# First W2 block in the place of a left operand, and other orders at the changes of stage, in a two-stage kernel (time mixing, then experts with a seven-product scheme)

**Trace summary.** One profiled execution on the slowest core, in us unless ns is written; L12 is line 12 of the kernel. 1 busy time (PEld: TensorE's weight loads), 2 busy tenths in 40 slices (PEclk: granted clock), 3 DMA queues, 4 the chain that ended last, 5 costly groups with the idle time before them and its releaser, 6 DMA issues.

```text
span 3072.6 us, 35691 instructions
## 1 busy us (share of the span) xinstructions
PE 2807.4 (91%) x12876; PEld 2348.9 (76%) x12876; DVE 2228.7 (73%) x2549; ACT 1358.4 (44%) x1939; POOL 1380.2 (45%) x952
## 2 busy tenths in 40 slices
PE   3677754999999999999899999999999999999998
PEld 2576753788878888888788888887888888877886
DVE  7999847877667776676577766775777666657775
ACT  5787722444444434444444344444443344434332
POOL 5988812335452253355433433456333333345333
PEclk9666656999999999999999999999999999999999
DMA  4454231456655546466645474566454644454445
GB/s 165 164 180 174 113 117 55 137 171 230 238 186 173 171 132 170 152 221 215 223 160 183 127 189 151 202 226 226 164 185 137 168 153 154 154 182 160 153 153 112
DMA packets 251324, 516.68 MB, mean 168 GB/s; under 512 B 16528, under 2 KB 82064, under 8 KB 251152
## 3 DMA queue, kind: packets, MB, share of 16 engines
q1 hardware_dynamic: 237184, 480.32, 45.3%
q0 software_dynamic: 13968, 34.08, 5.1%
HBM read 324.56 MB, written 189.79 MB: 167 GB/s over the span
## 4 chain that ended last, share of the span: by engine, by line
PE 76%; DMA 3%; DVE 3%; POOL 2%; issue 1%; ACT 0%; SPq 0%; DVEq 0%; POOLq 0%; ACTq 0%
PE bank L1822 25%; PE bank L1823 25%; PE bank L1824 25%; PE bank L1815 1%; DMA x_ring<-x_rows 1%; DMA raw<-in_L_ffn_W_dram 1%; DMA h_lo<-h_rows 1%; POOL ta L1193 1%; DMA b<-in_L_ffn_W_dram 1%; DVE over L1429 0%; DVE counts L1480 0%; DVE x_lo L1429 0%; POOL hs L1167 0%; POOL hs L1169 0%; DMA x_rows<-z_rows,index 0%
## 5 line engine op out<-in xcount | busy, mean ns | idle before, releaser
L1822 PE MATMUL bank<-v_hi,h_hi 128*128 128x512 f32 x1792 | 705.9, 394 | 28.2 <-DVE v_lo L1429 10.4
L1822 PE MATMUL bank<-x_hi,w_hi 128*128 128x512 f32 x1792 | 700.8, 391 | 5.0 <-DVE x_lo L1429 3.3
L1824 PE MATMUL bank<-v_hi,h_lo 128*128 128x512 f32 x1792 | 701.5, 391 | 0.0
L1823 PE MATMUL bank<-v_lo,h_hi 128*128 128x512 f32 x1792 | 701.4, 391 | 0.0
L1823 PE MATMUL bank<-x_lo,w_hi 128*128 128x512 f32 x1792 | 698.4, 390 | 0.0
L1824 PE MATMUL bank<-x_hi,w_lo 128*128 128x512 f32 x1792 | 698.3, 390 | 0.0
L1429 DVE TENSOR_TENSOR h_lo<-h_lo,h_hi 128x1024 fp32r<-128x1024 f32 x224 | 318.7, 1423 | 255.9 <-ACT h_hi L1256 255.9
L1256 ACT CAST h_hi<-h_lo 128x1024 fp32r<-128x1024 f32 x224 | 235.4, 1051 | 514.8 <-DMA h_lo<-h_rows 509.0
L1822 PEld LDWEIGHTS bank<-v_hi,h_hi 128*128 128x128 f32 x1792 | 339.1, 189 | 101.2 <-issue 31.4
L1822 PEld LDWEIGHTS bank<-x_hi,w_hi 128*128 128x128 f32 x1792 | 337.2, 188 | 76.3 <-ACT w_hi L1244 5.4
L1824 PEld LDWEIGHTS bank<-v_hi,h_lo 128*128 128x128 f32 x1792 | 338.9, 189 | 71.3
(11 more groups left out here) (195 smaller groups left out, 4064.2 us busy)
## 6 DMA issues: line engine op xcount, KB each, us to landing
h_lo<-h_rows SPq DMA_DIRECT2D x224, 512.0 KB, 4.1
raw<-in_L_ffn_W_dram SPq DMA_DIRECT2D x64, 1024.0 KB, 5.5
h_rows<-hs SPq DMA_DIRECT2D x64, 1024.0 KB, 4.4
b<-in_L_ffn_W_dram SPq DMA_DIRECT2D x128, 512.0 KB, 6.0
h_rows<-hp SPq DMA_DIRECT2D x64, 768.0 KB, 3.4
x_ring<-x_rows SPq DMA_DIRECT2D x84, 256.0 KB, 5.9
x_sb<-in_x_dram SPq DMA_DIRECT2D x32, 512.0 KB, 5.4
v_sb<-in_ctx_dram SPq DMA_DIRECT2D x32, 512.0 KB, 9.7
```

Of the source, the lines that this page charges most:

```text
L1822: nc.tensor.matmul(out, lh, rh, start=first, stop=False, skip_group_check=True)
L1823: nc.tensor.matmul(out, lh, rl, start=False, stop=False, skip_group_check=True)
L1824: return nc.tensor.matmul(out, ll, rh, start=False, stop=stop, skip_group_check=True)
```

**Old kernel.**

| what | value |
|---|---|
| median of 3 runs | 3075.72 us (3071.35 to 3077.89) |
| profiled execution | 3074.36 us |
| its span, first to last instruction | 3072.6 us |
| mean granted clock of PE | 0.94 of 2.4 GHz |
| PE busy | 2807.4 us (91%) |
| DVE busy | 2228.7 us (73%) |
| ACT busy | 1358.4 us (44%) |
| POOL busy | 1380.2 us (45%) |
| chain that ended last | PE 76% of the span, DMA 3%, DVE 3%, POOL 2% |

**Reference program.**

```python
def step(carry, kv_t):                       # time mixing, per batch row and channel
    aa, bb, pp = carry
    kt, vt = kv_t
    ww = u + kt
    q = jnp.maximum(pp, ww)
    y_t = (exp(pp - q) * aa + exp(ww - q) * vt) / (exp(pp - q) * bb + exp(ww - q))
    ...
x = x + wkv(time_decay, time_first, layernorm(x), ctx_2048)        # (8, 512, 1024)
# experts: N = 4096 tokens, D = 1024, E = 4, H = 4096, capacity 1024
z = layernorm(x).reshape(N, D)
logits = z @ Wg + bg
top_vals, top_idx = top_k(logits, 2)
probs = softmax over the two kept logits
for i in range(E):
    score = where(token has expert i among its two, probs[:, i], -inf)
    sel_p, sel_idx = top_k(score, capacity)
    h = gelu(z[sel_idx] @ W1[i])
    out = out.at[sel_idx].add(h @ W2[i] * p)
return x + out
```

**Modification.**

1. Tail of time mixing: batch 6 is transposed through two banks of `ps_dn`; DVE copies its halves 0 to 3, ACT 4 to 7, and `seed` of the last batch stands behind two copies on ACT and no longer behind eight. On PE all four halves 0 to 3 come ahead of the first `route`.
2. First pair: blocks are built in the order X0 to X6; the difference in `x2a` is made after the last sum; POOL makes the sums of tiles 1, 2 and 3, one sum at a time over the tiles, and DVE those of tile 0 alone.
3. The first b11 of each expert is loaded into `b11_first`, which lies where `x_ops[0]`'s high part was, and so waits for step 0 of the last pair and not for step 4; its DMAs stand ahead of `load_h` 1 on SP. The first `split_v` stands ahead of the first `gelu` of the last pair on ACT, and ahead of `combine` 1 on DVE.
4. POOL makes tb ahead of the last pair's `h_sums`, and SP's `spill_sums` of that pair moves from half 1 to half 4.
5. The very last product of expert 3 is computed bank by bank: 12 matmuls for each token tile instead of 6 for all tiles and 6 again.

```diff
...
             reciprocal(B - 1, CC - 1)
-            copy_z_t(B - 2, 0)
-            copy_z_t(B - 2, 1)
             factor(B - 1, CC - 1)
-            for i in range(2, CC):
-                copy_z_t(B - 2, i)
+            copy_late(B - 2, 4)
+            copy_late(B - 2, 5)
             seed(OUT, B - 1)
+            copy_late(B - 2, 6)
+            copy_late(B - 2, 7)
             normalise(B - 1, 0)
...
             residual(B - 1, 0, 2)
+            copy_late(B - 2, 0)
             residual(B - 1, 0, 3)
+            copy_late(B - 2, 1)
             output_stats(B - 1, 0)
+            copy_late(B - 2, 2)
+            copy_late(B - 2, 3)
...
+        x0_stack = ExitStack()
+        b11_first = sb("b11_first", [P, GP, HALF], F32, x0_stack)
+        x0_stack.close()
         x_ops = [x_op(k, ctx) for k in range(4)]
...
                 if p == PAIRS - 1:
-                    for ml, which in ((1, ()), (2, (0, 1)), (3, (2, 3))):
+                    sp.wait_ge(p1_mm, STEPS * n + 1)
+                    load_w2(e, 0, 0)
+                    for ml, which in ((1, ()), (2, (1,)), (3, (2, 3))):
                         sp.wait_ge(p1_mm, STEPS * n + 2 * ml)
                         load_h(e, ml)
...
-                if ml == 1:
-                    spill_sums(e, PAIRS - 1)
                 if ml >= 1 and ml + 3 < HALVES:
...
                     load_h(e, ml + 3)
+                if ml == 4:
+                    spill_sums(e, PAIRS - 1)
...
-            first_x_sums(1)
-            first_x_sums(3)
+            for k in range(4):
+                for t in range(1, HT):
+                    first_x_sum(t, k)
...
                     if p == PAIRS - 1:
                         t_sums(e, 0, 0)
+                        t_sums(e, 0, 1)
                     h_sums(e, p)
...
                 if not more:
                     split_h(e, 0)
+                    act.wait_ge(w_lo_done, STEPS * (n + 1))
+                    split_v(e, 0)
                 gelu(n, 0)
...
                 gelu(n, 2)
                 next_w(5)
-                if not more:
-                    split_v(e, 0)
                 gelu(n, 3)
...
-                        for kk in ((0, 1), (2,), (3,), (4,), (6,), (5,), ())[k]:
+                        for kk in ((0, 1), (2,), (3,), (4,), (5,), (6,), ())[k]:
...
+                if (e, g, i) == (E - 1, GROUPS - 1, STEPS - 1):
+                    if q == 0:
+                        return
+                    for t in range(HT):
+                        out = bank[(i % 2) * 4 + t]
+                        wait_evac(pe, e, g, i - 2, t)
+                        for r in range(4):
+                            ring = ml - 1 + r // 2
+                            last = product(out[:], [h[:, r % 2, t * P:(t + 1) * P] for h in h_slot[ring % 4]],
+                                           [v[:, r % 2] for v in v_slot[ring % 3]], False, r == 3)
+                        last.then_inc(y_mm, 1)
+                    return
...
```

More of the change, by code:

```diff
@@ L140, in z_buffer, with late_bank, on_dve, wait_late @@
             return ek[:, (B - 1) % 2] if b == B - 1 else z_sb[:]
-        def last_bank(i):
-            return ps_dn[:, i // 2 % 2, i % 2]
+        def late_bank(b, i):
+            return ps_dn[:, i // 2 % 2 if b == B - 1 else 0, i % 2]
+        def on_dve(b, i):
+            return i < 4 if b == B - 2 else i % 2 == 1
+        late_at = {}
+        late = [(b, i) for b in (B - 2, B - 1) for i in range(CC)]
+        for key in late:
+            late_at[key] = sum(1 for other in late[:late.index(key) + 1] if on_dve(*other) == on_dve(*key))
+        def wait_late(engine, b, i):
+            if on_dve(b, i):
+                engine.wait_ge(zt_copied_dve, late_at[b, i])
+            else:
+                engine.wait_ge(zt_copied, CC * (B - 2) + late_at[b, i])
         block = ctx.enter_context(nc.Block())
@@ L627, in route_last @@
                 last.then_inc(lg_done, 1)
[L629 to L632, removed]
+            for i in range(4):
+                transpose_late(B - 2, i)
+            route_late(B - 2, 0)
             for t in range(TT):
                 transpose_y(B - 1, 1, t)
[L635 to L643, removed]
-            transpose_last(1)
+            transpose_late(B - 2, 4)
+            transpose_late(B - 2, 5)
+            route_late(B - 2, 1)
+            transpose_late(B - 2, 6)
+            transpose_late(B - 2, 7)
+            route_late(B - 2, 2)
+            route_late(B - 2, 3)
+            transpose_late(B - 1, 0)
+            transpose_late(B - 1, 1)
             for t in range(TT):
                 if t + 1 < TT:
-                    transpose_last(2 * t + 2)
-                    transpose_last(2 * t + 3)
-                route_last(t)
+                    transpose_late(B - 1, 2 * t + 2)
+                    transpose_late(B - 1, 2 * t + 3)
+                route_late(B - 1, t)
 def feed_forward(nc, w1, w2, z_dram, out_rows, logits, ident, h_dram, xt_dram):
@@ L930, in wait_w_source, with v_source @@
                 engine.wait_ge(w1_in[n % 2], 16 * (n // 2 + 1))
-        def v_source(i):
-            return {0: b11, 1: ta, 2: tb, 3: b22, 4: b12, 5: b21, 6: ta}[i]
+        def v_source(g, i):
+            return {0: b11 if g else b11_first, 1: ta, 2: tb, 3: b22, 4: b12, 5: b21, 6: ta}[i]
         def wait_v_source(engine, e, g, i, q):
@@ L958, in load_w2 @@
                 j, c = ((0, 0), (0, 1), (1, 1), (1, 0))[which]
+                target = b11_first if (g, which) == (0, 0) else b_raw[which]
                 for q in range(2):
-                    sp.dma_start(b_raw[which][:, 2 * q:2 * q + 2],
+                    sp.dma_start(target[:, 2 * q:2 * q + 2],
                                  w2_v[e, g, j, c, :, 2 * q:2 * q + 2]).then_inc(w2_in[which][q], 16)
@@ L1177, in t_sums @@
                 last = STEPS * pair_of(e, PAIRS - 1)
-                out, left, right = ((ta, b12, b11), (tb, b22, ta), (b12, b22, b12), (ta, b21, tb))[which]
+                out, left, right = ((ta, b12, b11 if g else b11_first), (tb, b22, ta), (b12, b22, b12), (ta, b21, tb))[which]
                 if which == 0 and g:
@@ L1246, in split_x @@
             def split_x(e, k, t):
-                if e == 0 and k == 5:
+                if e == 0 and k == 6:
                     act.wait_ge(x_t_done, BLOCKS)
@@ L1692, in pair @@
                     read_lists(p // 2)
+                if not more:
+                    split_v(e, 0)
                 combine(e, p, 1)
```

125 lines of the change are left out of this document (61 added, 64 removed).

**Outcome.** The kernel now needs 1.7% less time.

The changed kernel takes 3024.6 us (median of four runs, 3017.6 to 3029.2), the kernel before, on the same chip, 3076.8 (3071.4 to 3080.4): ratio 0.983, 95% interval 0.981 to 0.985, 52 us less. Predicted were 3025. Five more runs of it, timed later beside the last experiments, gave 3024.7 (3019.1 to 3032.2).

What follows compares the result with a forecast made beforehand. PE was taken to bound the kernel from 541 us on, so only its waits could be gained. 38 + 6.5 + 4.7 + 1.4 = 50.6 us off the profiled 3074.4 gave 3024, as median 3025; range 3014 to 3046.

Steps and rivals of the forecast that it cites:

- four changes of stage: From stage one to stage two: both PE waits and their slow matmuls go; 38 us gained, bounds 20 to 40.
- tail of time mixing: End of time mixing: y transposes start earlier and `seed` follows its input; 6.5 us gained, ends 1.9 and 9.
- first pair: Expert 0's start: PE's waits for DVE's sums and the last X block shrink; 4.7 us gained, bounds -0.9 to 6.3.
- last product: Kernel's end: banks ready 2.7 apart let POOL issue the last scatter earlier; 1.4 us gained, bounds 0 and 1.4.
- b11 late: Changes of stage: b11's load lands 3 us later, PE stalls at step 6; 17 us lost, 3042; chance 0.15.
- b11 not earlier: Changes of stage: the queue, not step 0, bounds b11's load; PE still waits for it, 11 us, 3035; chance 0.06.
- new second wait: Changes of stage: tb, h or DVE's subtractions come 3 us late; 22 us lost, 3046; chance 0.06.
- the second wait: Change of stage: PE idle (5.04 us in expert 0) for an h block that SP loads only after `spill_sums`; it goes.
- rival for "slower": Changes of stage: `h_sums` after tb hold ACT's third evacuation and the casts behind it; 3082 or more; chance 0.02.
- what is late next is the second pair's first `w_lo`, about 0.5: Second pair of expert 0: after the X block's release, this DVE result holds PE, costing about 0.5 us.
- 1.1 + 3.4 + 1.5 - 0.8: Pair 0: wait for sums gone 1.1, X block wait 3.4, slow matmuls gone 1.5, less 0.8 of wait that stays.
- the prediction's sentence on the clock: Before pair 0's first step: unbroken transposes would lift PE's clock earlier, up to 1.6 us more gained.

**Why the prediction came out.**

| term | predicted | measured |
|---|---|---|
| four changes of stage | 38 (lost 40, new stalls 2) | 38.5 (lost 40.1, new stalls 1.6) |
| tail of time mixing | 6.5 | 7.9 on average, 5.6 to 12.5 |
| first pair | 4.7 | 1.5 on average |
| last product | 1.4 | 1.2 to 1.5 in most runs, 0 in others |
| sum | 50.6 | some 49, medians 52 |

*Changes of stage: right, step by step.* The load landed where the row of the same size at the same place said, so the rivals *b11 late* and *b11 not earlier* fell, and with no wait at half 4 or 5 the *new second wait*; step 6 waited 0.4 on average where 0.5 were put in, and that wait is the split ahead of `combine` 1, since it goes when the two are exchanged. The Trainium skill ("TensorE: Matmul & The Clock Gate", Part 2) says that PE is the only engine that reorders its instructions; the exchange agrees. Half 1 had its product without a wait. One statement was wrong without a price: tb ahead of the sums was counted as part of what removes the second wait, and it removes nothing while `spill_sums` stands at half 4. With `spill_sums` at half 1 tb ahead is harmful: the changes lose some 13 each, where the second waits of before, by the 24.9 that left with `spill_sums`, cost 6.2. The prediction's rival for "slower" sought the danger at ACT's evacuation alone, and it lies at SP, which holds back the h block that ACT stands at.

*Tail: right in its order, near in size by two errors that offset.* ACT's `seed` was the wait, the transposes of y come 1.2 to 2.8 earlier after those before them (9.6 to 10.4 us instead of 11.5 to 12.3), and PE is late next, as said. But the `route`s that were to keep PE until 412 were priced at 3.4 us each and took 1.85 to 2.05 (two in 3.84 at 406.25), so that batch 7's transposes came about 9.5 earlier and not 6.5. What takes it back on average, 1.7, is the clock behind them, for which the term had its ends and no price.

*First pair: the step that failed is "what is late next is the second pair's first `w_lo`, about 0.5".* Up to pair 1 the prediction had 5.2 (1.1 + 3.4 + 1.5 - 0.8), and the runs show 6.1: 1.4 ahead of the first product and 4.7 behind it. The surplus lies in the first step, which takes 4.82 us, and 5.82 with the old order, where six distances of starts are 0.43 to 0.57, the lower clock level, and in the changed kernel one; that is the gain that the prediction's sentence on the clock held to be possible. What is late next is DVE, not with the first `w_lo` but with `combine` 1 at the end of pair 1. `combine` 1 starts at 552.66 in the changed kernel and at 553.92 with the old order; counted from the first product, DVE's queue gains 1.6 of PE's 4.7. Ahead of it stand, in both orders, `w_sums` of pair 2, at 3.28 and 2.50 for two instructions each beside POOL's sums (1.28 and 1.41 a pair earlier, with POOL idle), two parts of a list, 1.22 each, and a wait of 1.20 for ACT's cast:

```profile
540.48 3.28 DVE L1456 TENSOR_TENSOR w_sum<-raw 128x512 f32<-128x512 f32 x2
543.67 2.50 DVE L1456 TENSOR_TENSOR w_sum<-raw,w_sum 128x512 f32<-128x512 f32 x2
546.09 1.22 DVE L1456 TENSOR_TENSOR later_hot<-iota_f,slot_f 128x1024 bf16<-128x1024 f32 x1
...
552.05 0.69 DVE L1456 TENSOR_TENSOR w_lo<-raw,w_hi 128x512 fp32r<-128x512 f32 x1 [1.20 <-ACT w_hi L1271]
552.66 0.68 DVE L1456 TENSOR_TENSOR hp<-bank,kept 128x512 f32<-128x512 f32 x1
```

In the trace of before DVE was just in time there, behind a PE that was late: `combine` 1 ended at 564.97, step 6 began at 565.1, pair 1 took 19.17, and no wait named DVE.

```profile
564.28 0.69 DVE L1429 TENSOR_TENSOR hp<-bank,kept 128x512 f32<-128x512 f32 x1
```

The prediction followed PE's waits through pair 0 and stopped at its end. So the term is 3.2 too large, and what stays of it is nearly all the wait ahead of the first product.

*The sum.* The terms now give some 49, the medians 52, with an interval of 46 to 58 from the ratios. The two profiles that are 49.7 apart (before, and the changed kernel's second) divide as 5.9 up to the first product, 2.3 to pair 2, 38.9 at the changes of stage, 1.9 in front of expert 3 (there before waited 1.70 for ACT's cast of W1), 1.4 at the end, and -0.7 for the rest. What of the 3 us between the terms and the medians is the change's can't be told from these runs. So 3025 was met with 3.2 too much in the first pair and 1.4 too little in the tail. That the median came within 0.4 us of it is luck, since a median is uncertain by 3 us or more.

**What to carry to other kernels.**

A load that is late is often not late itself: ask what its queue stands at, and move that; here two moved lines of SP gave half of the whole gain. After removing a wait, follow every engine's queue to its next meeting with the bound engine, at least one round past the end of the change, for an engine that was exactly in time behind a late one takes the gain back. And where the clock makes the same instructions 6 us longer or shorter, one pair of profiles can't price an edit; several can, each counted from the last place that the edit doesn't touch.

**What was not expected of the hardware.**

A wait pays part of itself back: once DVE stops, POOL's two-input sums go from 2.15 to 2.28 us to 1.28, and DVE's subtraction from 2.31 (834.65 in the changed kernel) to 1.23 once POOL stops (822.77). The Trainium skill ("SBUF — State Buffer", Who interferes with whom) says that a DVE instruction with two SBUF inputs contends with a GpSimd one that reads SBUF; the rows agree, and both sides pay.

An indirect DMA's issue on POOL takes 1.54 us, but one of the last sixteen, about 19 us ahead of the last matmul, took 3.5 to 4.7 in ten of fourteen profiles. All ten have the new order of the last product. In the three with the old order, and in one with the new, it is the next issue that is long, at 2.0 to 2.2. DVE subtracts SBUF tiles at that time; that this is the cause was not tried, nor how the order comes into it.
